# First attention of a two-layer block on one core: owners of tiles at its end, two scatters behind a subtraction, lent fill between scores and transposes

## What was changed

On VectorE the step `owners(0)` is no longer taken in batch 6 behind the scores of group 2, but in batch 7 behind the last choice of experts (group 3), so ahead of the last output. On GpSimd the step after the subtractions of batch 6, group 3, scatters one block of rows (k = 2, two indirect DMAs) instead of two, and the step after those of batch 7, group 0, five blocks instead of four. On TensorE, in batches 3 and 5, the order around the lent tenth fill becomes scores of group 2, lent work, transposes of group 1, relative scores; it was lent work, scores, relative scores, transposes.

```diff
             SHARED = {(2, 3): 1, (4, 0): 1, (4, 2): 1, (4, 3): 1, (5, 3): 1, (6, 0): 1, (6, 1): 1,
-                      (6, 2): 1, (6, 3): 1, (7, 3): 1}
+                      (6, 3): 1, (7, 3): 2}
...
                 if (b + 1, 10) in LENT:
+                    scores(b, p, 2, two)
                     lend(b + 1, 10)
-                    scores(b, p, 2, two)
+                    transposed(b, 1, two)
                     relative(*n, 1, third)
+                    relative(*n, 2, two)
                 else:
                     if more:
                         relative(*n, 1, third)
                     scores(b, p, 2, two)
-                if more:
-                    relative(*n, 2, two)
-                transposed(b, 1, two)
+                    if more:
+                        relative(*n, 2, two)
+                    transposed(b, 1, two)
                 scores(b, p, 2, third)
...
         scatter(0, range(1, 2))
         yield
-        scatter(0, range(2, 4))
+        scatter(0, range(2, 3))
         yield
         inverse_deviation(2)
-        scatter(0, range(4, PART))
+        scatter(0, range(3, PART))
         yield
...
             if k == 1:
                 places(0)
                 yield
+            if k == 2:
+                owners(0)
+                yield
             shares(k)
             yield
-            if k == 1:
-                owners(0)
-                yield
         statistics(3)
```

## The program it belongs to

```python
# first attention: 16 heads of 8, causal, relative scores by a skew
q = (LN(x) @ Wq.T + bq);  k = (ctx @ Wk.T + bk);  v = (ctx @ Wv.T + bv)
Srel = _skew(einsum('bhsd,ld->bhsl', q, Er))
attn = softmax(where(causal, (q @ k.T + Srel) / sqrt(8), -inf))
x = x + attn @ v
# first experts: 8 experts, the best 2 of each token
w, idx = top_k(LN(x) @ Wr, 2);  w = softmax(w)
x = x + sum over the two of w * (silu(h W1) * (h W3)) W2
# then a second attention and a second mixture of 16 experts
```

## The kernel as it stood

| | us |
|---|---|
| median of 3 runs | 624.37 |
| lowest, highest | 622.45, 626.82 |
| profiled execution, its time | 623.31 |
| profiled execution, its span | 621.5 |

### Profiler output for the unedited kernel

The page is one execution under the profiler, slowest core; times in us unless marked ns, Lnnn a source line. Parts: engine busy times, 40 slices in busy tenths (PEclk is TensorE's granted clock), DMA queues, the critical chain, the costliest instruction groups (busy, mean ns, idle before and its releaser), DMA issues. The chain is left out here.

```text
span 621.5 us, 11815 instructions
## 1 busy us (share of the span) xinstructions
PE 542.0 (87%) x3456; PEld 376.2 (61%) x3456; DVE 422.5 (68%) x1474; ACT 386.5 (62%) x828; POOL 261.8 (42%) x249
## 2 busy tenths in 40 slices
PE   3778898888888877996997999999999887999997
PEld 2455566566565654774785666667666555676764
DVE  3285766668666766661764788888888674878863
ACT  2567777767765544662674687778678754455443
POOL 5245554645643781374533503130121402554543
PEclk9699999999997879997998999999999998999999
DMA  8799999898895992455332302210410101000000
GB/s 268 225 337 313 295 308 310 246 318 263 269 265 159 313 341 63 103 149 150 91 85 72 78 9 52 44 43 18 129 34 1 35 1 40 1 18 0 19 18 17
DMA packets 106990, 85.46 MB, mean 138 GB/s; under 512 B 7440, under 2 KB 102672, under 8 KB 106800
## 3 DMA queue, kind: packets, MB, share of 16 engines
q1 hardware_dynamic: 103728, 79.91, 43.9%
q0 software_dynamic: 2192, 4.72, 2.5%
q10 hardware_dynamic: 1008, 0.08, 0.1%
HBM read 39.86 MB, written 36.44 MB: 123 GB/s over the span
## 5 line engine op out<-in xcount | busy, mean ns | idle before, releaser
L273 POOL TENSOR_TENSOR a_Tm<-a_T,a_rowmax 128x512 f32<-128x512 f32 (+1 forms) x58 | 85.0, 1469 | 92.0 <-DVE a_rowmax L348 89.2
L1618 DVE TENSOR_REDUCE a_nmax<-bank 128x2 f32<-128x512 f32 x128 | 87.2, 695 | 21.2 <-PE bank L1843 14.0
L1740 ACT ACTIVATE a_PT<-bank 128x512 f32<-128x512 f32 x128 | 74.0, 608 | 37.1 <-PE bank L1860 36.9
L348 DVE CUSTOM_DVE_ANT_0 a_T<-bank,a_tr 128x128 f32<-128x128 f32 (+1 forms) x256 | 75.4, 353 | 20.6 <-PE bank L645 20.5
L495 ACT COPY a_qe<-bank 128x512 f32<-128x512 f32 x96 | 54.8, 596 | 32.1 <-PE bank L634 28.4
L2524 PE MATMUL bank<-m_s_xparts,m_s_parts 128*128 128x512 f32 x216 | 67.6, 449 | 1.0 <-PEq L2009 0.9
L503 ACT ACTIVATE a_PT<-bank 128x512 f32<-128x512 f32 x96 | 54.6, 608 | 17.4 <-PE bank L654 16.5
L1860 PE MATMUL bank<-a_qm,a_kmask 128*128 128x256 f32 x256 | 62.7, 327 | 1.7 <-DVE a_qm L1627 0.8
L2206 POOL TENSOR_TENSOR m_s_hid<-m_s_scaled,m_s_bcS 128x512 f32<-128x512 f32 x32 | 41.2, 1291 | 49.9 <-DVE m_s_scaled L2344 43.1
L654 PE MATMUL bank<-identity,a_Tm 128*128 128x128 f32 x384 | 55.3, 281 | 7.9 <-ACT a_PT L503 4.3
L1860 PEld LDWEIGHTS bank<-a_qm,a_kmask 128*128 128x128 f32 x256 | 42.3, 191 | 27.0 <-issue 17.6
(11 more groups left out here) (215 smaller groups left out, 1148.1 us busy)
## 6 DMA issues: line engine op xcount, KB each, us to landing
relative_scores<-a_qe SPq DMA_DIRECT2D x32, 512.0 KB, 4.9
a_tr<-relative_scores SPq DMA_DIRECT2D x32, 512.0 KB, 6.2
relative_scores<-a_qe SPq DMA_DIRECT2D x32, 256.0 KB, 4.5
a_tr<-relative_scores SPq DMA_DIRECT2D x32, 256.0 KB, 4.7
a_kmask<-a_kst SPq DMA_DIRECT2D x64, 128.0 KB, 4.2
m_s_xt<-m_slots SPq DMA_DIRECT2D x22, 128.0 KB, 2.6
m_slots_out<-m_s_ys SPq DMA_DIRECT2D x22, 128.0 KB, 1.8
m_slots<-m_s_zeros SPq DMA_DIRECT2D x6, 384.0 KB, 7.4
```

Of the source, the lines that this page charges most:

```text
L273: nc.gpsimd.tensor_tensor(Tm[:, g % 2, :, c], T[:, g % 2, :, c], rowmax[:, g % 2, t, :].unsqueeze(2).to_broadcast([P, HH, P * (t + 1)]), A ...
L348: ins = nc.vector.tensor_tensor_reduce(out=T[:, g % 2, hh, c], in0=src[:, k * n:k * n + n], in1=tr[:, g, hh, c], scale=1.0, scalar=LOWEST, ...
L1618: nc.vector.tensor_reduce(nmax[:, g % 2, f // 2, c:c + QUAD + 1:QUAD], score_bank(u, f)[:].rearrange("p (h j) -> p h j", j=S), AX.X, ALU.m ...
L1740: nc.scalar.activation(PT[:, g % 2, f].rearrange("p j i -> p (j i)"), stb[f % 2][:], ACT.Exp, scale=SCALE).then_inc(pt_ready, 1)
```

## Measured

Run time went down by 0.8%.

| | before | after |
|---|---|---|
| median of 20 runs, us | 624.58 | 619.35 |
| lowest, highest, us | 620.59, 628.49 | 616.69, 623.63 |
| profiled execution, span, us | 621.5 | 618.8 |
| TensorE busy (PE), us | 542.0 | 540.4 |
| VectorE busy, us | 422.5 | 422.0 |

The ratio is 0.992, with a 95% interval from 0.9902 to 0.9939: faster, by 5.2 us. The spans of the two profiled executions differ by only 2.7 us. That is because the profile of after is already 2.84 us late at 92 us, where the instructions are still the same (they differ from batch 3 on), and it is 2.56 us late at 208 us. That lateness does not belong to the change.

A forecast was written before the change was run, and what follows sets the result against it. It took the last two batches of the first attention to be bound by engines waiting for each other in turn; -3.7 us for owners and scatters plus 0.4 for lending made -3.3, so 621.1 us, between 617.8 and 624.3.

The forecast's parts named there:

- The waits: Batches 6 and 7 of the first attention: TensorE waits less with owners and scatters moved, 3.7 us gained for both, not 4.5.
- The owners at the end: End of the first attention: nine operations of 2.2 us fit VectorE's 3.54 us idle time before the reciprocal; nothing charged.
- The remaining scatters: GpSimd, after batch 7's group 0 subtraction: they end near 233.5 us, before TensorE wants the rows at about 239.4.
- The lending: Batches 3 and 5: ScalarE gets its next relative scores about 0.25 us later; 0.2 us charged for each, 0.4 in all.
- The strongest way to a slower end: Owners delay TensorE's value load, transposes delay ScalarE over a microsecond per lent batch, early gains are absorbed; then 626 us.

## Review

### Why the prediction was right, and what it missed

The prediction said 621.1 us, 3.3 us faster, with a range from 617.8 to 624.3 us; measured was 619.35 us against 624.58 us, 5.2 us faster. The main cause of the gain is that TensorE waits less in batches 6 and 7 of the first attention (a wait of 2.04 us went, with one of 0.80 us in its place, and one of 1.60 us fell to 0.38 us), and that the half clock behind these waits went with them. The stretch from batch 6, group 2, to the attention's end fell from 32.63 to 27.36 us, at a mean granted clock of 1.00 instead of 0.84. The direction, the place and the waits were right; the clock was left out of the sum, and that is the step that failed. That the time lies inside the range owes something to luck, as errors offset each other: the clock gave some 1.6 to 1.9 us that the sum did not have, and 0.5 us of longer waits and 0.6 us for the owners, which it did not have either, took part of it back.

- **The waits.** The prediction had 3.7 us for the owners and scatters together: GpSimd would start the subtraction of batch 6, group 3, only 1.0 us earlier and end it 1.5 us earlier, and two scatters of 1.27 us each would be out of the way of the next. These terms add up to 4.0 us, not to 3.7. Measured were 1.04, 1.6 and 2.54 us, and the second transposes of batch 7, group 0, came 4.13 us earlier. The two parts do not disturb each other up to there: the owners moved alone gave 1.62 us and the scatters moved alone 2.52 us, 4.14 us in sum. Some 0.3 us of the 4.13 may be clock: in batch 6 a matmul of the scores takes 0.77 us in the profile of before, and in two others with the same wait it takes 0.50 us, with the second transposes 0.26 and 0.28 us earlier.
- **The clock.** The kernel before had a granted clock of 0.66 from 210 to 215 us, behind a wait of 2.04 us, and 0.62 from 220 to 229 us, around waits of 1.60 and 1.19 us; the clock has two levels, 1.2 and 2.4 GHz, so these are mixtures. The prediction counted the waits and not what TensorE does slower after them. With the kernel before left as it was and only these last two waits filled with nine needless matmuls, the clock from 220 to 229 us was 1.00, and from the second transposes to the attention's end it took 16.42 us instead of 18.05 us. Four more profiles lie on the same line: at a clock of 0.87 it took 17.80 us with the owners moved alone and 17.80 us with only the lending changed, at 0.91 it took 17.14 us in a second profile of the latter, and at 1.00, with the scatters moved alone, 16.42 us. The Trainium skill, "TensorE: Matmul & The Clock Gate", in its section "HAM oscillation — how this bites in real kernels", tells of a kernel whose waits put the array back to half clock again and again, so that the next matmuls start slow. Its waits are for DMA and last about 3 to 5 us; in this case's trace half clock came around waits of 1.60 and 1.19 us as well.
- **Not every wait of this size brings half clock.** With the change TensorE still waits 1.19 us ahead of the second transposes, at a clock of 1.00 before and behind. With only the lending changed, a wait of 1.51 us in batch 6 had no half clock behind it. Which waits bring it, the runs do not settle.
- **How much is which.** The 5.27 us of the stretch are 4.13 us up to the second transposes and 1.14 us behind them. Behind them full clock is worth 1.63 us, and 0.49 us comes back: TensorE is early now and waits 0.68 us for a row maximum and 0.98 us for an output of VectorE, where it was 0.19 and 0.48 us with the waits filled. So, as an estimate from single profiles, the waits gave 3.8 to 4.1 us, near the 3.7 us predicted, the clock 1.6 to 1.9 us, and 0.5 us was given back. The timed executions point the same way: the kernel before had a mean granted clock of 0.9622 over 50 of them and the kernel after 0.9674 over 20, and among those of before a clock higher by 0.01 goes with a time shorter by 3.5 us, which makes about 1.8 us of that difference. Such a line through executions does not show by itself what causes what.
- **The owners at the end.** The prediction charged nothing for them. TensorE's sequencer loads the owners as register values behind the weighted sums. Before, they had long been ready, and TensorE stood 1.56 us; after, VectorE has them ready at 237.74 us, while TensorE's last sums run until 237.96 us, and TensorE stands 2.17 us. That costs 0.61 us, in each of the three kernels with the owners moved. That the nine operations fit into VectorE's idle time was right: its wait ahead of the reciprocal is still 2.12 us.
- **The remaining scatters.** The prediction had them end near 233.5 us, well before TensorE wants the rows. Counted from ScalarE's same copy in batch 6 in each kernel, they ended at 234.9 us by the times of before, and TensorE did not wait for the rows. With the scatters moved alone they ended at 237.1 us by the same count, and TensorE waited 1.32 us for the rows: the slack was smaller than argued.
- **The lending.** The prediction charged 0.4 us. TensorE's wait ahead of the lent transposes of batch 3 fell from 1.21 to 0.56 us, but with the lending alone the two normalizations beside batches 3 and 5 stayed 52.8 us apart, and without the lending the gain was all there (0.9939, interval 0.9904 to 0.9974). ScalarE's order did not change there, and its next copy of relative scores was not late either: it starts 4.08 us after the normalization in both kernels.
- **The strongest way to a slower end**, owners and transposes each delaying a chain by more than a microsecond, did not come: the owners cost 0.61 us, the transposes nothing that the runs show. Longer waits of TensorE for VectorE did come, and took back 0.49 us.
- **What is left open.** From the first tanh of the experts to the end the profile of before takes 375.4 us and that of after 373.4 us, with the same instructions. With only the lending changed it was 371.6 us in one profile. So this part moves by microseconds from one execution to another, and it can't be put down to the change. Whether the change has a price at the experts' start is open too. The profile of after loses 1.4 us there to half clock. Half clock stands at the same place in the profiles of the owners alone and of the scatters alone, while that of both moved with the lending as before has full clock, as have the four profiles in which neither was moved. Three of four against none of four is too little to tell a price from chance.

### What to carry to other kernels

A wait of TensorE can be worth more than its length, by what the clock does behind it: before a wait of one or two microseconds is priced, read the granted clock of the stretch that follows, and the mean time of the same matmuls there and elsewhere. Cut the stretch at a fixed instruction, so that what a wait gave and what the clock gave stand apart, and compare more than two profiles, as the half clock moves between executions. Work moved to idle time at a stage's end must be ordered by who needs it first: here the operations fit in, and still their reader waited 0.61 us more.

### What the runs showed of the hardware

Two things were not expected. With nine matmuls whose result is thrown away put into waits of 1.60 and 1.19 us, the granted clock stayed at 1.00 where it had been 0.62, and the rest of the attention took 16.42 us instead of 18.05 us; the ratio of the whole kernel was 0.9962 (0.9926 to 0.9999), which only just excludes no effect. And where half clock falls differs between executions: behind the wait in batch 6 it came in four of the five profiles with the owners still there, and at the experts' start four matmuls took 2.58 us in the profile of the whole change and 1.53 us in that with the lending put back. The Trainium skill, "TensorE: Matmul & The Clock Gate", Part 1, says of the number of slow matmuls at a kernel's start that it varies from run to run; the profiles here show such a variation in the middle of a kernel.
